# Moving score, bias and norm work among the engines in three groups of a post-norm attention and FFN block

**Profiler page.** The page is one execution under the profiler, slowest core; times in us unless marked ns, Lnnn a source line. Parts: engine busy times, 40 slices in busy tenths (PEclk is TensorE's granted clock), DMA queues, the critical chain, the costliest instruction groups (busy, mean ns, idle before and its releaser), DMA issues.

```text
span 730.5 us, 11735 instructions
## 1 busy us (share of the span) xinstructions
PE 711.2 (97%) x4368; PEld 551.7 (76%) x4368; DVE 386.0 (53%) x988; ACT 373.1 (51%) x900; POOL 187.0 (26%) x198
## 2 busy tenths in 40 slices
PE   7999899999999999999999999999999999999994
PEld 6777577777777677776688888888888888888883
DVE  4766576666667665577552322553344533544335
ACT  3676676767776776777765653322232222322230
POOL 0011610347132660418833233221020002000004
PEclk9999999999999999999999999999999999999998
DMA  9821453346741577314688964852321013000111
GB/s 306 222 79 30 87 135 126 87 98 143 204 135 59 123 168 235 75 39 116 154 179 162 209 148 145 219 193 79 144 70 45 0 43 129 0 1 1 57 59 59
DMA packets 97207, 83.35 MB, mean 114 GB/s; under 512 B 64128, under 2 KB 73344, under 8 KB 97024
## 3 DMA queue, kind: packets, MB, share of 16 engines
q1 hardware_dynamic: 90624, 62.69, 30.8%
q0 software_dynamic: 6528, 19.93, 12.1%
HBM read 59.53 MB, written 22.02 MB: 112 GB/s over the span
## 4 chain that ended last, share of the span: by engine, by line
PE 92%; POOL 4%; DVE 2%; issue 1%; DMA 1%; ACT 0%; POOLq 0%; SPq 0%; DVEq 0%
PE bank L1506 16%; PE bank L1507 16%; PE bank L1293 12%; PE bank L1372 9%; PE bank L1514 7%; PE bank L1513 7%; PE bank L1311 6%; PE bank L1355 5%; PE bank L1330 5%; PE bank L1393 5%; POOL z_tok L684 1%; PE bank L1404 1%; PE bank L1259 1%; POOL xT_lo L717 1%; DVE probs L1048 1%; POOL z_tok L810 1%
## 5 line engine op out<-in xcount | busy, mean ns | idle before, releaser
L840 ACT ACTIVATE probs<-probs,neg_max 128x128 f32<-128x128 f32 (+3 forms) x256 | 140.3, 552 | 3.0 <-DVE neg_max L1048 2.9
L1048 DVE CUSTOM_DVE_ANT_0 probs<-bank,causal 128x128 f32<-128x128 f32 (+3 forms) x256 | 111.7, 484 | 41.2 <-PE bank L1355 41.2
L1166 DVE SCALAR_TENSOR_TENSOR hid<-bank,u_scale,silu 128x512 f32<-128x512 f32 x64 | 48.0, 750 | 157.2 <-PE bank L1507 156.0
L1506 PE MATMUL bank<-xT_hi,gateT 128*128 128x512 f32 x256 | 99.7, 389 | 0.0
L1507 PE MATMUL bank<-xT_lo,gateT 128*128 128x512 f32 x256 | 99.6, 389 | 0.0
L1506 PE MATMUL bank<-xT_hi,upT 128*128 128x512 f32 x256 | 99.6, 389 | 0.0
L1507 PE MATMUL bank<-xT_lo,upT 128*128 128x512 f32 x256 | 99.6, 389 | 0.0
L1372 PEld LDWEIGHTS bank<-ident,probs 128*128 128x128 f32 x640 | 71.5, 140 | 35.0 <-issue 24.2
L948 ACT ACTIVATE silu<-bank,g_scale 128x512 f32<-128x512 f32 x64 | 44.0, 688 | 102.2 <-PE bank L1507 102.2
L898 ACT ACTIVATE probsT<-bank 128x512 f32<-128x512 f32 x80 | 47.7, 596 | 92.0 <-PE bank L1372 90.1
L954 ACT ACTIVATE hid_hi<-hid 128x512 fp32r<-128x512 f32 x58 | 36.7, 632 | 107.7 <-DVE hid L1166 107.7
(11 more groups left out here) (105 smaller groups left out, 1164.0 us busy)
## 6 DMA issues: line engine op xcount, KB each, us to landing
halves<-x_tok SPq DMA_DIRECT2D x7, 1024.0 KB, 6.4
x_tok<-halves SPq DMA_DIRECT2D x7, 1024.0 KB, 8.2
scan_buf<-in_L_ffn_gate_w_dram SPq DMA_DIRECT2D x4, 1024.0 KB, 6.1
scan_buf<-in_L_ffn_up_w_dram SPq DMA_DIRECT2D x4, 1024.0 KB, 5.4
scan_buf<-in_L_ffn_down_w_dram SPq DMA_DIRECT2D x4, 1024.0 KB, 5.3
w_int<-in_L_ffn_gate_w_dram POOLq DMA_DIRECT2D x16, 256.0 KB, 3.0
w_int<-in_L_ffn_up_w_dram POOLq DMA_DIRECT2D x16, 256.0 KB, 3.2
w_int<-in_L_ffn_down_w_dram POOLq DMA_DIRECT2D x16, 256.0 KB, 4.0
```

Of the source, the lines that this page charges most:

```text
L840: nc.scalar.activation(probs[qb][:, j, :], probs[qb][:, j, :], ACT.Exp, bias=neg_max[:, qb, j:j + 1], scale=-1.0, accum_out=row_sum[:, qb, ...
L1048: nc.vector.tensor_tensor_reduce(out=probs[qb][:, j, :], in0=score[j][:, first:first + w], in1=causal[:, S - w:S], scale=-SCALE, scalar=-F ...
L1166: nc.vector.scalar_tensor_tensor(out=hid[:, i % 2, :], in0=bank[:, :], scalar=u_scale[:, i:i + 1], in1=silu[:, i % 2, :], op0=ALU.mult, op ...
L1506: nc.tensor.matmul(acc[n][:, :], w[:, c, cols], form(xT_hi[:, c, :]), start=c == 0, stop=False)
```

**Old kernel.**

| what | value |
|---|---|
| median of 3 runs | 732.45 us (732.33 to 734.13) |
| the profiled execution | 732.33 us, its span 730.5 us |
| TensorE matmul busy | 711.2 us, 97% |
| TensorE weight load busy | 551.7 us, 76% |
| VectorE busy | 386.0 us, 53% |
| ScalarE busy | 373.1 us, 51% |
| GpSimd busy | 187.0 us, 26% |
| granted TensorE clock | 0.996 |
| the chain that ended last | TensorE 92%, GpSimd 4%, VectorE 2% |

**Computes.**

```python
def block(x, w_qkv, b_qkv, w_out, b_out, gate_w, gate_scale, up_w, up_scale, down_w, down_scale):
    # x: (4, 512, 512) f32; 16 heads of 32; weights of the FFN are int32 in 0..63, hidden width 2048
    qkv = einsum('bsd,ed->bse', x, w_qkv) + b_qkv
    q, k, v = per_head(qkv)
    scores = einsum('bhqd,bhkd->bhqk', q, k) / sqrt(32) + causal
    att = einsum('bhqk,bhkd->bhqd', softmax(scores), v)
    x = layernorm(x + att @ w_out.T + b_out)
    Wg, Wu, Wd = ((w - 128) * scale[:, None] for w, scale in the three pairs)
    h = silu(x @ Wg.T) * (x @ Wu.T)
    return layernorm(x + h @ Wd.T)
```

**Patch.** Five things move; the computation stays as it is.

- The scores, maxima and exponentials of block 2 of the last group are made in steps 13 to 15 of group 14, and not at the start of group 15. In group 15 `normalise(14)` and `att_hi(14)` go to steps 1 and 2, as in the other groups.
- The 24 output products of group 14 are spread over steps up to 12, and not put in the first seven; the variance after them goes from step 9 to step 13.
- On GpSimd, two of the four `apply_norm` tiles of batch element 2 go from group 14 to group 15, and `add_bias` of the last batch element goes from groups 14 and 15 to behind them, ahead of the last `att_lo`.
- For batch element 1, in group 2, `next_lo` (the rest part of x) goes from GpSimd to VectorE, and ScalarE's `next_hi` from steps 3 to 6 to steps 3, 5, 6 and 7.
- Of the four output weight tiles, transposed in groups 3 and 4, one goes from step 4 to step 5 and one from step 6 to step 13 in each group.

```diff
--- before.py
+++ after.py
@@ -54,16 +54,22 @@
     def scores_at(G, s):
         if G == GROUPS - 1:
             return {0: (0, (3,))}.get(s)
+        if G == GROUPS - 2 and s == 13:
+            return 1, (2,)
         return SCORE_STEPS.get(s)
 
     def maxima_at(G, s):
         if G == GROUPS - 1:
             return {0: (0, 3, (0, 1)), 1: (0, 3, (2, 3))}.get(s)
+        if G == GROUPS - 2 and s == 13:
+            return 1, 2, (0, 1, 2, 3)
         return MAX_STEPS.get(s)
 
     def exponentials_at(G, s):
         if G == GROUPS - 1:
             return {1: (0, 3, (0, 1)), 2: (0, 3, (2, 3))}.get(s)
+        if G == GROUPS - 2 and s > 13:
+            return 1, 2, ((0, 1), (2, 3))[s - 14]
         return EXP_STEPS.get(s)
 
 
@@ -81,13 +87,13 @@
     INVERSE_STEP = 15
     SLOTS = 7
     X_STEPS = [1, 2, 3, 4]
-    X_FIRST = [3, 4, 5, 6]
+    X_FIRST = [3, 5, 6, 7]
 
 
     W_TILES = [(kind, n) for n in range(2) for kind in "qk"] + [("v", t) for t in range(NT)] + [
         (kind, n) for n in range(2, NG) for kind in "qk"] + [("o", n) for n in range(ND)]
     NW = len(W_TILES)
-    W_STEPS = {(0, 4): 8, (0, 7): 9, (1, 4): 10, (1, 7): 11, (3, 4): 12, (3, 6): 13, (4, 4): 14, (4, 6): 15}
+    W_STEPS = {(0, 4): 8, (0, 7): 9, (1, 4): 10, (1, 7): 11, (3, 5): 12, (3, 13): 13, (4, 5): 14, (4, 13): 15}
 
 
     W_ORDER = list(range(8)) + [W_STEPS[at] for at in sorted(W_STEPS)]
@@ -129,7 +135,7 @@
         if g == 3:
             return ([("v", b + 1, 0), ("v", b + 1, 1)] + ahead, EVEN) if b < LAST else ([], [0] * STEPS)
         before = [("o", b - 1, t) for t in range(QH, NT)]
-        return (before + ahead, AMONG_X) if b < LAST else (before, AMONG_X[:8] + [0] * (STEPS - 8))
+        return (before + ahead, AMONG_X) if b < LAST else (before, [4, 4, 0, 4, 0, 4, 2, 0, 2, 0, 2, 0, 2, 0, 0, 0])
 
     def tasks_at(s):
         return [i for i in range(BLOCKS) if TASK_STEPS[i] == s]
@@ -723,14 +729,13 @@
                 nc.gpsimd.tensor_copy(inv_wide[:, :, :, :], inv_sum[:, :, :].unsqueeze(3).broadcast_to(
                     (P, NT, HG, HD))).then_inc(inv_widened, 1)
 
-            def add_bias(b, tiles=range(NT)):
+            def add_bias(b):
 
                 pool.wait_ge(bias_o_loaded, 16)
                 pool.wait_ge(z_loaded, b * 16 + 16)
-                for t in tiles:
+                for t in range(NT):
                     last = nc.gpsimd.tensor_tensor(residual(b)[:, t, :], residual(b)[:, t, :], bias_o[:, :], ALU.add)
-                    if t == NT - 1:
-                        last.then_inc(res_ready, 1)
+                last.then_inc(res_ready, 1)
 
             def shorten(n):
 
@@ -759,27 +764,28 @@
                 b, g = divmod(G, NG)
                 if g == 2:
                     join(b + 1)
-                    next_lo(b + 1, 0)
-                    next_lo(b + 1, 1)
+                    if b > 0:
+                        next_lo(b + 1, 0)
+                        next_lo(b + 1, 1)
                 if G > 0:
                     att_lo(G - 1)
-                if g == 2:
+                if g == 2 and b > 0:
                     next_lo(b + 1, 2)
                     next_lo(b + 1, 3)
-                    if b == LAST:
-                        add_bias(LAST, range(QH))
                 if G == GROUPS - 1:
-                    add_bias(LAST, range(QH, NT))
+                    apply_norm(LAST - 1, 2)
+                    apply_norm(LAST - 1, 3)
                     store_third()
                     choose_path()
                 widen_inverse(G)
                 if 1 <= G <= 3 * CHUNKS:
                     shorten(G - 1)
                 if g == 2 and b > 0:
-                    for t in range(NT):
+                    for t in range(NT if b < LAST else 2):
                         apply_norm(b - 1, t)
                 if g == 0 and b > 0:
                     add_bias(b - 1)
+            add_bias(LAST)
             att_lo(GROUPS - 1)
             for t in range(NT):
                 apply_norm(B - 1, t)
@@ -883,12 +889,6 @@
                 for s in range(STEPS):
                     for c in x_at(G, s):
                         next_hi(b + 1, c)
-                    if s == 0 and G == GROUPS - 1:
-                        exponential(G, 2, 0)
-                        exponential(G, 2, 1)
-                        att_hi(G - 1)
-                        exponential(G, 2, 2)
-                        exponential(G, 2, 3)
                     if exponentials_at(G, s):
                         ahead, qb, heads = exponentials_at(G, s)
                         for j in heads if G + ahead < GROUPS else ():
@@ -896,7 +896,7 @@
                     for i in tasks_at(s):
                         if i % 2 == 0:
                             evict_task(act, G, i, lambda o, i: nc.scalar.activation(o, i, ACT.Copy))
-                    if s == 2 and 0 < G < GROUPS - 1:
+                    if s == 2 and G > 0:
                         att_hi(G - 1)
                     if G == GROUPS - 1 and s == 6:
                         nc.scalar.activation(minus_exact[:, :], half_power[:, 0:1], ACT.Silu).then_inc(act_warm, 1)
@@ -1026,6 +1026,12 @@
                 tok = slice(t * P, (t + 1) * P)
                 nc.vector.tensor_tensor(xT_lo[:, :, tok], bank_of("x", 0, t)[:, :].rearrange("p (c q) -> p c q", c=ND),
                                         xT_hi[:, :, tok].bitcast(F32), ALU.subtract).then_inc(drained_of("x", 0, t), 1)
+
+            def next_lo(n, c):
+
+                dve.wait_ge(x_hi_done, NT + ND * (n - 1) + c + 1)
+                nc.vector.tensor_tensor(xT_lo[:, c, :], x_whole[:, c, :], xT_hi[:, c, :].bitcast(F32),
+                                        ALU.subtract).then_inc(xT_done, 1)
 
             def queries_or_keys(kind, G):
 
@@ -1128,10 +1134,6 @@
                 for s in range(STEPS):
                     for job in ENDED.get(G * STEPS + s, []):
                         take(job)
-                    if s == 0 and G == GROUPS - 1:
-                        for j in range(HG):
-                            tile_max(G, 2, j)
-                        normalise(G - 1)
                     if maxima_at(G, s):
                         ahead, qb, heads = maxima_at(G, s)
                         for j in heads if G + ahead < GROUPS else ():
@@ -1139,18 +1141,20 @@
                     for i in tasks_at(s):
                         if i % 2 == 1:
                             evict_task(dve, G, i, nc.vector.tensor_copy)
-                    if s == 1 and 0 < G < GROUPS - 1:
+                    if s == 1 and G > 0:
                         normalise(G - 1)
                     if s == 2:
                         inverse_sum(G, 0)
                     if s == 9:
                         inverse_sum(G, 1)
+                    for c in x_at(G, s) if b == 0 else ():
+                        next_lo(1, c)
                     if (G, s) in W_STEPS:
                         w_lo(W_STEPS[G, s])
                     for job in ENDED.get(G * STEPS + s, []):
                         if job[0] == "o":
                             output_statistics(*job[1:])
-                    if g == 2 and s == 9 and b > 0:
+                    if g == 2 and s == (13 if b == LAST else 9) and b > 0:
                         variance(b - 1, mv_done, var_done)
             normalise(GROUPS - 1)
 
@@ -1431,8 +1435,6 @@
                 jobs, counts = FILLING[G]
                 between_tasks = chain(*(products(job) for job in jobs))
                 for s in range(STEPS):
-                    if s == 0 and G == GROUPS - 1:
-                        scores(G, (2,))
                     for m in products_at(STEPS) if s == 0 and G > 0 else ():
                         weighted_values(G - 1, m)
                     if s in SCORE_STEPS:
```

**Outcome.** Slower: a run takes 0.59% more time than it did.

The changed kernel takes 739.73 us (median of 15 runs, 738.24 to 745.54) against 734.48 us for the kernel before beside it (15 runs, 732.33 to 738.97). The ratio is 1.0059, 95% interval 1.0042 to 1.0078: slower by 0.6%, about 4.3 us.

A forecast was written before the change was run, and what follows sets the result against it. The prediction took TensorE, busy 97% of the span, to bound the kernel. Terms of 0.3 (group 2), 1.7 (attT_lo) and 1.0 us (add_bias), less some slack, gave about +2.5 us, or 735.0 us, range 732.0 to 738.0.

The forecast's parts named there:

- the change acts only in groups 2, 14 and 15: Whole kernel: the change acts only where other engines hold TensorE up, in these attention groups; the FFN is left alone.
- attT_lo of group 14: Group 15: normalising group 14 and its att_hi stand behind the last block's maxima and exponentials; attT_lo about 358.5 us, +1.7 us.
- the last score block starts about when it did: Group 14 into 15: maxima and exponentials stand ahead of the last eviction, so the last score block starts about unchanged.
- add_bias ahead of the last attT_lo: Group 15: four add_bias tiles (5 us) delay the last attT_lo to near 371 us; +1.0 us.
- Group 2: VectorE makes xT_lo faster than GpSimd, but each piece waits in its order for ScalarE's xT_hi; 0 to +0.5 us.
- The slack: Whole sum: some unspecified slack taken off 0.3 + 1.7 + 1.0, giving about +2.5 us.
- The faster outcome: Groups 14 and 15: group 15 comes forward, 1.02 and 0.74 us waits go, 731.3 us; faster by over 0.3%: chance 0.10.

**Why the prediction was right about the direction and wrong about the size.**

The forecast was 735.0 us, 2.5 us over the kernel before, with a range up to 738.0. The kernel took 739.7 us, slower by 0.6% or about 4.3 us (interval 3.1 to 5.7) by the ratio, and by 6.5 us in the two traced spans. The main cause is waiting of TensorE in two places, 5.8 of these 6.5 us. Groups 14 and 15 of the attention, when they alone were changed, took 45.35 us in place of 41.92 up to the first gate product of the FFN. Groups 3 and 4, when only the four output weight tiles were moved (two of them to step 13), took 2.4 us more. Both stretches are steady: all traces in which they are as in the kernel before lie within 0.1 us of 41.9 and of 45.5 us.

- **The weight tiles: the step that failed.** The prediction said that the change acts only in groups 2, 14 and 15, and its sum had no term for groups 3 and 4, nor a reason for leaving it out; the title, too, counts three groups where five are changed. In each of groups 3 and 4 the transpose of a weight tile was moved from step 6 to step 13, two steps ahead of the inverse's transpose (that of the reciprocal row sums), which takes the same one of three work banks next. The bank comes free only after ScalarE's copy and VectorE's subtraction, so the inverse's transpose waited 0.98 us in each of the two groups, and each group grew by 1.2 us. With only the tiles moved the two groups took 47.8 us in place of 45.4, and the kernel's lowest time was 734.33 against 731.89. The engines did the same work; what had changed was how close a bank's two readers stood ahead of the job that wanted the bank next.
- **attT_lo of group 14: later as forecast, but the term was too small.** It was put 1.7 us later, since normalising and att_hi now stand behind the last maxima and exponentials. TensorE went on 2.5 us later, the group's own start taken off. Two causes stand behind one another in this. With normalise and att_hi put first, 1.4 us came back. The other 1.1 us is GpSimd's: the prediction reckoned that two of the four apply_norm tiles now go behind attT_lo, but not that the variance they need was moved from step 9 to step 13. The two tiles that stayed ahead began 5.2 us later in the group than the four did before, and ended 1.1 us later. It was also said that the last score block starts about when it did. It started 1.0 us later, since TensorE waited 1.30 us for the last eviction, behind four maxima and the statistics of an output tile on VectorE.
- **add_bias ahead of the last attT_lo: as forecast, 1.0 us and 1.0 measured** (16.66 us from TensorE's going on to the first gate product, in place of 15.67). With add_bias moved to where GpSimd idles in group 14, the 0.68 us wait went away; in the one trace of that kernel a fall of the clock cost 1.2 us in the same stretch, and the median of its times was no lower.
- **Group 2: little to see.** 0 to 0.5 us was forecast for VectorE's making xT_lo in place of GpSimd; the changed kernel lost 0.8 us in its trace, and with group 2 changed alone 0.1 us. How much of the 0.8 is the move's stays open.
- **The slack.** The terms 0.3, 1.7 and 1.0 add up to 3.0 us, from which 0.5 us was taken off as slack; no wait in the traces gave that back.
- **The faster outcome did not happen.** It was held possible that the earlier scores and spread products bring group 15 forward, that waits of 1.02 and 0.74 us go, and that the time is 731.3 us (the two waits alone, taken from 732.45, give 730.7). The first of these waits did go, but waits of 0.5 and 1.30 us came, and the second became 2.23 us. From group 14's start to group 15's first product with v it was 18.5 us before and 18.4 after.

With 2.3 us for the tiles, 2.5 in place of 1.7 for attT_lo, 0.3 for group 2 and 1.0 for add_bias as they were, and no slack, the sum would have been 6.1 us, near the 6.5 us between the traces and the 5.9 us between the lowest times.

**What to carry to other kernels.**

Where a few banks are shared in turn by jobs of different kinds, a job's place counts less by its matmuls than by how long its readers hold the bank and who takes it next: put those with two readers in a chain (a copy, then a subtraction that needs it) far ahead of the next short job that is waited for. And give every moved line of a diff a term in the sum, even those that only look like tidying. When a producer on a slow engine feeds TensorE, read what stands ahead of it in that engine's order, and ahead of its own inputs on the others; work that nobody waits for soon, such as add_bias, goes where that engine idles. And where work is moved off a slow engine's path, look at what it needs: two norm tiles fewer in front helped little here, because the variance for the other two had been moved back.

**What the runs showed of the hardware.**

The granted clock can fall behind a wait of about 2.5 us or less, but does not always. In group 2 of the changed kernel it was 0.60 from 77.8 to 82.0 us, a mean of its two levels of 2.4 and 1.2 GHz, so most of that stretch ran at 1.2 GHz, behind a wait of 2.49 us (busy time of TensorE, its weight load, VectorE, ScalarE and GpSimd with counts, then granted clock, DMA share, GB/s):

```profile
74.30:77.80 3.50, 0.78 (x16) 0.16 (x9) 3.50 (x8) 3.18 (x9) 3.50 (x4) 1.00 0.00 0
77.80:82.00 4.20, 4.17 (x28) 3.58 (x29) 4.20 (x13) 3.17 (x12) 0.91 (x1) 0.60 0.40 90
82.00:86.00 4.00, 4.00 (x26) 3.28 (x26) 2.90 (x12) 2.47 (x11) 1.09 (x2) 0.99 1.08 201
```

There eight transposes took 1.97 us, where at full clock they take 1.09. Behind three like waits for attT_lo in group 15 (2.23 us in the changed kernel, 2.24 us with groups 14 and 15 alone changed, 2.24 us with add_bias moved to group 14 as well) it stayed at 1.00 twice and fell in the third, to 0.67 and 0.83. In group 2 it fell to 0.62 behind a wait of 1.45 us with VectorE's xT_lo alone changed. With group 2 as in the kernel before it stayed at 1.00 in that kernel's trace and fell to 0.80 and 0.77 in another, behind the same waits of some 0.9 and 1.15 us. The Trainium skill, in "TensorE: Matmul & The Clock Gate", under "What's actually happening", says that the clock gate follows how busy the engine has been of late and that activity releases it; the low clock behind a nearly idle stretch agrees, and the two outcomes of the same wait show that the wait's length alone doesn't decide it.

VectorE's subtraction of two SBUF tiles and a GpSimd copy held one another up. In the changed kernel the first xT_lo piece took 1.72 us while GpSimd's four copies ran, 0.68 us at best otherwise, and those four copies took 4.91 us where the kernel before shows 4.44. With group 2 alone changed, where the piece and a copy likewise started within 0.02 us of one another, the piece took 0.69 us and the copy 1.68 us in place of 1.15: one of the two pays, and not always the same. The Trainium skill, in "SBUF — State Buffer", under "Who interferes with whom", says that a VectorE instruction with two SBUF inputs contends with a GpSimd instruction that reads SBUF; the trace agrees.

One wait in the FFN can lengthen an execution by some 6.5 us. Of the eight traces, three show ScalarE waiting some 6 us for a piece of down weights, and TensorE behind it for some 4 us and more; these lines are from the kernel with group 2 alone changed:

```profile
393.68 1.33 ACT L920 ACTIVATE downT<-stage,minus_zero 128x512 fp32r<-128x512 bf16 x2 [5.63 <-DMA stage<-down_short]
```

```profile
396.49 0.79 PE L1516 MATMUL bank<-xT_hi,gateT 128*128 128x512 f32 x1 [3.87 <-DVE hid L1176]
```

The part from the first gate product to the end was 364.5, 364.5 and 365.1 us in these three and 358.0 in the other five, those of the kernel before and of the changed one among them. What makes the transfer late in some executions wasn't tried. By the times, 5 of the 15 executions of the kernel before took over 737.5 us and 1 of 15 of the changed one over 741, and the medians (5.2 us apart) stand nearer than the lowest times (5.9) and the traces (6.5). That those six executions had this wait, and that the later start of the FFN hides it in the changed kernel, would fit and isn't shown.
